# Second attention: 16-bit integer queries and keys in three parts on two engines, absolute peaks ahead of the row maxima

### What is the reference?

```python
def quant_act(x, bit):
    n = 2 ** (bit - 1) - 1
    s = jnp.max(jnp.abs(x)) / n
    xq = jnp.clip(ste_round(x / s), -n - 1, n)
    return (xq * s, s)
def int_softmax(x, s, output_bit=8):
    x_int = x / s
    x_int = x_int - jnp.max(x_int, axis=-1, keepdims=True)
    exp_int, es = _int_exp(x_int, s)
    ...
xq, xs = quant_act(query, 8)
q, _ = quant_linear(xq, xs, wq, bq)
k, _ = quant_linear(xq, xs, wk, bk)
v, _ = quant_linear(xq, xs, wv, bv)
q, qs = quant_act(q, 8)
k, ks_ = quant_act(k, 8)
v, vs = quant_act(v, 8)
q = q * scaling
...
aw = jnp.einsum('ntd,nsd->nts', q, k)
aw, aws = quant_act(aw, 8)
probs, ps = int_softmax(aw, aws, 8)
probs, ps = quant_act(probs, 8)
attn = jnp.einsum('nts,nsd->ntd', probs, v)
attn, as_ = quant_act(attn, 8)
out, _ = quant_linear(attn, as_, wo, bo)
```

### What was edited?

- Queries and keys are rounded to 16-bit integers (`l1_qi`, `l1_ki`) in three parts of 256, 512 and 448 columns. VectorE rounds the first part of both and the second part of the queries, ScalarE the other three; VectorE then makes bf16 of the integers, the keys with the mask of odd and even heads. Scores of a tile wait for the part that the tile lies in, and ScalarE drains the first two tiles between its rounding passes.
- In the loop over the score tiles only the absolute peaks are taken. The row maxima of tiles 0 and 1 are taken while the peak is turned and spread, those of tiles 2 to 9 in the first steps of the softmax, between its constants and its loop.
- The values are rounded to 16-bit integers by ScalarE after it has drained the scores, and VectorE copies them to bf16 in the loop.
- The projection's matmuls wait only for the transposed tiles and for the banks that they use, not for all five ScalarE passes over the transposed tiles.
- GpSimd's unpacking of the last network's weights starts at the projection's first piece, where it had waited for the first score tile, and its last three products wait for the fourth score tile.
- Constants are written earlier, and the product of two scales is moved.

```diff
@@ -1640,13 +1640,15 @@
 
-        def peak(dve, step, which, n):
+        def peak(dve, step, which, n, meanwhile=None):
 
...
             nc.vector.tensor_scalar(peak_diag[0:n, 0:n], ident[0:n, 0:n], peak_row[0:n, 0:1], None, ALU.mult).then_inc(peak_diag_ready.sem, 1)
+            if meanwhile:
+                meanwhile()
             dve.wait_ge(peak_spread.sem, peak_spread.done(i))
@@ -1665,6 +1667,10 @@
         def l1_weights_vector(dve, step, t):
+            if t == 0:
+                for i, value in enumerate((-0.6931, 0.96963238 / C0, 1.0 / C0, -0.5, 0.5)):
+                    nc.vector.memset(sm_const[:, i:i + 1], value)
+                nc.vector.memset(pow_b[:, :], 127.0 * 2.0 ** 23).then_inc(step.sem, step.one())
             if t == 1:
@@ -1719,10 +1725,15 @@
         l1_scored, l1_s_ready, l1_s_peaked = Count("l1_scored"), Count("l1_s_ready"), Count("l1_s_peaked")
+        v_inv_ready, l1_v_quant = Count("v_inv_ready", y_done, PAIRS), Count("l1_v_quant", y_ready, PAIRS)
         CHUNKS = [(0, 512), (512, 512), (1024, TOKENS - 1024)]
...
         PIECE_BANKS = [5, 3, 0, 1, 2, 6, 4]
-        HALVES = [(0, 640), (640, TOKENS - 640)]
+        PARTS = [(0, 256), (256, 512), (768, TOKENS - 768)]
+        PART_OF = [0, 0, 1, 1, 1, 1, 2, 2, 2, 2]
+        l1_qi = ring[:, 1024:2304].bitcast(I16).rearrange("p (c n) -> p c n", c=KD)
+        l1_ki = ring[:, 2304:3584].bitcast(I16).rearrange("p (c n) -> p c n", c=KD)
+        l1_vi = ring[:, 4352:5632].bitcast(I16).rearrange("p (c n) -> p c n", c=KD)
         x_s, q_s, aw_s, x0, bq_i, cq_i = (small[:, i:i + 1] for i in range(6))
...
@@ -1821,11 +1833,37 @@
             nc.vector.reciprocal(small[:, 12:14], small[:, 9:11]).then_inc(qk_inv_ready.sem, 1)
-            for i, (a, n) in enumerate(HALVES):
-                dve.wait_ge(qk_biased.sem, qk_biased.done(2 * i + 1))
+            dve.wait_ge(qk_inv_ready.sem, qk_inv_ready.done(0))
+
+            def quantised(to, which, part):
+                a, n = PARTS[part]
+                nc.vector.tensor_scalar(to[:, :, a:a + n], l1_f[:, 2 * which:2 * which + 2, a:a + n], small[:, 12 + which:13 + which], None,
+                                        ALU.mult).then_inc(step.sem, step.one())
+
+            def keys(part):
+                a, n = PARTS[part]
                 for m in range(2):
-                    nc.vector.tensor_scalar(l1_kb[:, :, m, a:a + n], l1_f[:, 2:4, a:a + n], ROUND, odd_even[:, m:m + 1], ALU.subtract, ALU.mult)
-                nc.vector.tensor_scalar(l1_qb[:, :, a:a + n], l1_f[:, 0:2, a:a + n], ROUND, None, ALU.subtract).then_inc(qk_ready.sem, 1)
+                    w = nc.vector.tensor_scalar(l1_kb[:, :, m, a:a + n], l1_ki[:, :, a:a + n], odd_even[:, m:m + 1], None, ALU.mult)
+                return w
+
+            def queries(part):
+                a, n = PARTS[part]
+                return nc.vector.tensor_copy(l1_qb[:, :, a:a + n], l1_qi[:, :, a:a + n])
+
+            quantised(l1_ki, 1, 0)
+            quantised(l1_qi, 0, 0)
+            dve.wait_ge(step.sem, step.sofar())
+            keys(0)
+            queries(0).then_inc(qk_ready.sem, 1)
+            quantised(l1_qi, 0, 1)
+            dve.wait_ge(step.sem, step.sofar())
+            queries(1)
+            dve.wait_ge(qk_biased.sem, qk_biased.done(0))
+            keys(1).then_inc(qk_ready.sem, 1)
+            nc.vector.tensor_tensor(small[:, 25:26], small[:, 9:10], small[:, 10:11], ALU.mult).then_inc(step.sem, step.one())
+            dve.wait_ge(qk_biased.sem, qk_biased.done(2))
+            keys(2)
+            queries(2).then_inc(qk_ready.sem, 1)
             for i in range(12, 18):
@@ -1845,15 +1883,18 @@
             act.wait_ge(qk_inv_ready.sem, qk_inv_ready.done(0))
-            for a, n in HALVES:
-                for m in (1, 0):
-                    nc.scalar.activation(l1_f[:, 2 * m:2 * m + 2, a:a + n], l1_f[:, 2 * m:2 * m + 2, a:a + n], ACT.Identity,
-                                         bias=round_b[:, :], scale=small[:, 12 + m:13 + m]).then_inc(qk_biased.sem, 1)
+            for m, part in ((1, 1), (1, 2), (0, 2)):
+                a, n = PARTS[part]
+                nc.scalar.activation((l1_qi, l1_ki)[m][:, :, a:a + n], l1_f[:, 2 * m:2 * m + 2, a:a + n], ACT.Copy,
+                                     scale=small[:, 12 + m:13 + m]).then_inc(qk_biased.sem, 1)
+                if part == 2:
+                    score_kept(act, 1 - m)
 
...
             pe.wait_ge(l1_w_ready.sem, l1_w_ready.done(3))
-            pe.wait_ge(l1_xq_ready.sem, l1_xq_ready.done(NT // 2 - 1))
             for i, (m, a, n) in enumerate(PIECES):
+                if i < 7 and PIECE_BANKS[i] in XBANK:
+                    pe.wait_ge(l1_xq_ready.sem, l1_xq_ready.done(XBANK.index(PIECE_BANKS[i])))
                 pe.wait_ge(l1_xT_ready.sem, l1_xT_ready.done(min((a + 511) // (2 * P), NT // 2 - 1)))
@@ -1866,27 +1907,23 @@
 
+        def row_peak(step, t):
+            nc.vector.tensor_reduce(sm_max[:, t, :], by_head(l1_s[:, t, :]), AX.X, ALU.max).then_inc(step.sem, step.one())
+
         def l1_score_vector(dve, step):
...
                 dve.wait_ge(l1_s_ready.sem, l1_s_ready.done(t))
-                nc.vector.tensor_reduce(sm_max[:, t, :], by_head(l1_s[:, t, :]), AX.X, ALU.max).then_inc(step.sem, step.one())
                 nc.vector.tensor_reduce(tile_peak[:, t:t + 1], l1_s[:, t, :], AX.X, ALU.max, apply_absolute_value=True).then_inc(l1_s_peaked.sem, 1)
...
             nc.vector.tensor_reduce(peak_in[:, 0:1], tile_peak[:, :], AX.X, ALU.max).then_inc(peak_cand.sem, 1)
-            peak(dve, step, "scores", 2)
-            nc.vector.tensor_scalar(small[:, 11:12], peaks[:, 1:2], 1.0 / 127.0, None, ALU.mult).then_inc(step.sem, step.one())
-            dve.wait_ge(step.sem, step.sofar())
-            nc.vector.reciprocal(small[:, 14:15], small[:, 11:12]).then_inc(step.sem, step.one())
-            dve.wait_ge(step.sem, step.sofar())
-            nc.vector.tensor_scalar(l1_f[:, 4:6, 0:TOKENS], l1_f[:, 4:6, 0:TOKENS], small[:, 14:15], ROUND, ALU.mult, ALU.add).then_inc(step.sem, step.one())
-            nc.vector.memset(l1_f[:, 4:6, TOKENS:PADDED], ROUND).then_inc(step.sem, step.one())
-            dve.wait_ge(step.sem, step.sofar())
+            row_peak(step, 0)
+            peak(dve, step, "scores", 2, lambda: row_peak(step, 1))
 
...
             for t in range(NT):
-                pe.wait_ge(qk_ready.sem, qk_ready.done(t // 5))
+                pe.wait_ge(qk_ready.sem, qk_ready.done(PART_OF[t]))
                 if t >= 2:
@@ -1899,11 +1936,16 @@
 
+        def score_kept(act, t):
+            act.wait_ge(l1_scored.sem, l1_scored.done(t))
+            nc.scalar.copy(l1_s[:, t, :].rearrange("p (c r x) -> p r c x", c=KD, r=4),
+                           score_banks(t).rearrange("p r (c x) -> p r c x", c=KD)).then_inc(l1_s_ready.sem, 1)
+
         def l1_score_scalar(act):
-            for t in range(NT):
-                act.wait_ge(l1_scored.sem, l1_scored.done(t))
-                nc.scalar.copy(l1_s[:, t, :].rearrange("p (c r x) -> p r c x", c=KD, r=4),
-                               score_banks(t).rearrange("p r (c x) -> p r c x", c=KD)).then_inc(l1_s_ready.sem, 1)
+            for t in range(2, NT):
+                score_kept(act, t)
+            act.wait_ge(v_inv_ready.sem, v_inv_ready.done(0))
+            nc.scalar.activation(l1_vi[:, :, 0:TOKENS], l1_f[:, 4:6, 0:TOKENS], ACT.Copy, scale=small[:, 14:15]).then_inc(l1_v_quant.sem, 1)
 
...
@@ -1948,25 +1990,26 @@
         def l1_softmax_vector(dve, step):
-            nc.vector.memset(sm_const[:, 0:1], -0.6931)
-            nc.vector.memset(sm_const[:, 1:2], 0.96963238 / C0)
-            nc.vector.memset(sm_const[:, 2:3], 1.0 / C0)
-            nc.vector.memset(sm_const[:, 3:4], -0.5)
-            nc.vector.memset(sm_const[:, 4:5], 0.5)
-            nc.vector.memset(pow_b[:, :], 127.0 * 2.0 ** 23).then_inc(step.sem, step.one())
+            def shifts(tiles, op):
+                s = slice(tiles[0], tiles[-1] + 1)
+                if op == 0:
+                    nc.vector.tensor_scalar(sm_shift[:, s, :], sm_max[:, s, :], kq, ROUND, ALU.mult, ALU.add).then_inc(step.sem, step.one())
+                else:
+                    nc.vector.tensor_scalar(sm_shift[:, s, :], sm_shift[:, s, :], ROUND, None, ALU.subtract).then_inc(step.sem, step.one())
+
             nc.vector.reciprocal(small[:, 24:25], peaks[:, 0:1]).then_inc(step.sem, step.one())
-            nc.vector.tensor_tensor(small[:, 25:26], small[:, 9:10], small[:, 10:11], ALU.mult).then_inc(step.sem, step.one())
+            nc.vector.scalar_tensor_tensor(aw_s, peaks[:, 0:1], HD ** -0.5 / 127.0, small[:, 25:26], ALU.mult, ALU.mult).then_inc(step.sem, step.one())
+            nc.vector.tensor_scalar(small[:, 11:12], peaks[:, 1:2], 1.0 / 127.0, None, ALU.mult).then_inc(step.sem, step.one())
             dve.wait_ge(step.sem, step.sofar())
```

(39 more changed lines are left out.)

### Where does the old version spend its time?

One profiled execution on the slowest core, in us unless ns is written; L12 is line 12 of the kernel. 1 busy time (PEld: TensorE's weight loads), 2 busy tenths in 40 slices (PEclk: granted clock), 3 DMA queues, 4 the chain that ended last, 5 costly groups with the idle time before them and its releaser, 6 DMA issues.

```text
span 514.7 us, 9626 instructions
## 1 busy us (share of the span) xinstructions
PE 400.0 (78%) x3584; PEld 286.5 (56%) x3585; DVE 313.2 (61%) x856; ACT 238.3 (46%) x507; POOL 154.0 (30%) x192
## 2 busy tenths in 40 slices
PE   5788876768798989999978983721992247699997
PEld 4566654656587874444544962321441235589996
DVE  2989878888573521222321267678998987546633
ACT  4346554355644411222221115880695767666561
POOL 4388764688420340000000171044010001214310
PEclk9999999898988998999999995755556557999999
DMA  8941111790007023111110136000000000000002
GB/s 282 385 176 21 20 23 22 315 416 11 3 0 277 31 88 102 31 42 43 42 31 22 25 98 251 0 3 1 1 1 0 3 4 2 0 2 0 1 22 76
DMA packets 18513, 36.95 MB, mean 72 GB/s; under 512 B 2424, under 2 KB 14916, under 8 KB 17060
## 3 DMA queue, kind: packets, MB, share of 16 engines
q1 hardware_dynamic: 17540, 33.85, 19.0%
q0 software_dynamic: 928, 2.49, 1.5%
HBM read 29.19 MB, written 5.90 MB: 68 GB/s over the span
## 4 chain that ended last, share of the span: by engine, by line
PE 47%; DVE 23%; ACT 11%; issue 8%; POOL 7%; DMA 2%; SPq 1%; DVEq 0%; ACTq 0%; POOLq 0%
PE psum L1404 9%; PE psum L1406 5%; PE psum L2529 5%; PE psum L2562 3%; PE psum L1444 2%; POOL front L1353 2%; POOL expert_rows L1346 2%; PE psum L2568 2%; PE psum L1036 2%; PE psum L908 2%; ACT experts L1845 1%; PE psum L2546 1%; PE psum L1461 1%; DVE ring L952 1%; PE psum L675 1%
## 5 line engine op out<-in xcount | busy, mean ns | idle before, releaser
L1404 PE MATMUL psum<-experts,ring 128*64 x128 | 46.4, 506 | 0.6 <-ACT ring L1553 0.6
L1405 PE MATMUL psum<-experts,ring 128*64 128x512 f32 (+1 forms) x128 | 46.4, 506 | 0.0
L1205 DVE TENSOR_TENSOR ring<-ring,psum 128x512 f32<-128x512 f32 x13 | 8.9, 688 | 56.1 <-PE psum L1405 34.4
L1353 POOL DMA_INDIRECT front<-expert_results,slot_of x10 | 9.5, 950 | 108.7 <-DMA expert_results<-ring 106.0
L1444 PE MATMUL psum<-front,shared 128*128 128x256 f32 (+1 forms) x160 | 36.0, 380 | 0.0
L1444 PEld LDWEIGHTS psum<-front,shared 128*128 128x128 f32 x160 | 30.3, 197 | 3.5
L2529 PE MATMUL psum<-experts 128*128 128x256 f32 (+1 forms) x120 | 27.5, 372 | 4.6 <-ACT experts L2592 4.6
L1404 PEld LDWEIGHTS psum<-experts,ring 128*64 128x64 f32 x128 | 16.6, 139 | 22.4 <-issue 18.9
L1406 PE MATMUL psum<-experts,ring 128*128 x80 | 28.0, 490 | 1.3 <-issue 1.3
L654 PE MATMUL psum<-experts,ring 128*128 128x256 f32 x108 | 25.1, 382 | 3.5 <-DVE experts L508 1.5
L2529 PEld LDWEIGHTS psum<-experts 128*128 128x128 f32 x120 | 21.8, 190 | 7.6 <-ACT experts L2592 5.4
(11 more groups left out here) (385 smaller groups left out, 1112.4 us busy)
## 6 DMA issues: line engine op xcount, KB each, us to landing
experts<-in_experts SPq DMA_DIRECT2D x8, 1536.0 KB, 12.5
experts<-in_x SPq DMA_DIRECT2D x9, 384.0 KB, 9.0
expert_rows<-zeros SPq DMA_DIRECT2D x1, 1664.0 KB, 14.4
ring<-expert_rows SPq DMA_DIRECT2D x26, 64.0 KB, 2.2
shared<-in_shared SPq DMA_DIRECT2D x1, 1536.0 KB, 18.5
experts<-in_ffn_q SPq DMA_DIRECT2D x1, 1536.0 KB, 6.5
experts<-in_ffn_s SPq DMA_DIRECT2D x1, 1536.0 KB, 9.8
experts<-in_pos_embed SPq DMA_DIRECT2D x1, 1152.0 KB, 9.3
```

The source lines that it names most:

```text
L1353: nc.gpsimd.indirect_dma_start(moved[0:n, t, :], None, ys_dram, bass.IndirectOffsetOnAxis(ap=slot_of[0:n, t:t + 1], axis=0)).then_inc(rows ...
L1404: nc.tensor.matmul(out[0:HALF, :], rows[:, 0:HALF], slot_w(t, block, k, n), **flags)
L1405: return nc.tensor.matmul(out[HALF:P, :], rows[:, HALF:P], own_w(t, block, k, n), **flags)
```

### How long did it take before?

| | value |
|---|---|
| time, median of 3 runs | 515.29 us (513.92 to 517.82) |
| the profiled execution's own time | 516.46 us |
| its span in the trace | 514.7 us |
| TensorE busy | 400.0 us, 78% of the span |
| VectorE busy | 313.2 us, 61% |
| ScalarE busy | 238.3 us, 46% |
| GpSimd busy | 154.0 us, 30% |
| VectorE busy from 345 to 359 us | 13.25 us of 14.00 |
| VectorE busy from 359 to 369 us | 8.38 us of 10.00 |
| VectorE busy from 369 to 399 us | 27.76 us of 30.00 |

### What was expected?

VectorE was taken as the bound. Projection 1.3, quantisation about 3 and peaks 6.0 us put the exchange about 10 us earlier; 2 us leaving and 4.8 entering left about 8, called net 9: 506.3 us, range 503.0 to 510.5.

### Faster or slower?

The edit saved 1.9% of the run time.

The changed kernel takes 504.38 us (median of 10 runs, 500.44 to 509.07); the kernel before, run beside it, takes 513.83 us (10 runs, 510.90 to 517.82). The ratio is 0.981, 95% interval 0.9772 to 0.9849. The medians differ by 9.4 us, and no run of one kernel reaches into the spread of the other. One run of the changed kernel, that of 509.07 us, was disturbed and is left out of the ratio.

A forecast was written before the change was run, and what follows sets the result against it.

The forecast's parts named there:

- The projection: Matmuls start at the second transposed tile, about 2 us earlier; ScalarE becomes the limit; gain counted as 1.3 us.
- Rounding queries and keys to 16-bit integers in three parts: Before the score peaks: no 3.69 us wait, cheap integer reads, three new VectorE passes; VectorE reaches the peaks about 3 us sooner.
- The wait of 3.69 us: Before the query and key casts: VectorE idles 3.69 us until ScalarE's first scaling pass over queries and keys is done.
- The ten reductions fewer in the score loop: Score peaks: ten of 20 VectorE reductions of 0.6 us leave the loop, worth 6.0 us.
- The exchange: Peak exchange of the scores: ends about 10 us earlier, and the LoRA chain with it.
- 2 us of value rounding and constants: Behind the exchange: 1.5 us of value rounding, its wait and the small constants leave VectorE, 2 us.
- 4.8 us of row maxima: Behind the exchange: eight row maxima of 0.6 us enter on VectorE while TensorE is still in the LoRA products.
- the loop 8 us ahead at the column sums: Softmax loop: about 8 us ahead at the point that stood at 369.08 us before.
- The step that failed: Softmax loop to the end: ScalarE, nearly as loaded as VectorE, may keep some of the 8 us; net gain 9 us.
- the wait for the column sums: Start of the softmax loop: TensorE's LoRA products, starting behind the exchange, release VectorE only at 369.08 us.
- The strongest way to the other side: GpSimd's weight passes stretch VectorE's quantisation and the loop gives back the rest: about 516 us; slower by over 1%: 0.03.

### Why was the prediction right, and where its account was not?

The forecast was 506.3 us, 9 us less than before, in a range of 503.0 to 510.5 us; measured were 504.38 us and, against the runs beside it, 9.4 us less. The measure used below is the stretch between two fixed points of the traces, from the first peak exchange of the second attention to its last: 105.9 us before and 95.2 us after, 10.7 us less.

The main cause of the gain is that the peak exchange of the scores comes 11.2 us earlier, counted from the first exchange of the stage. TensorE's LoRA products start behind that exchange, and so does VectorE's list of softmax work. The softmax ends about 34 us after the LoRA products' start: 33.99 us before and 34.47 us after, so that 11.2 us of earlier start become 10.7 us at the end. Two kernels show that TensorE's chain holds the end as well as VectorE's list does. With VectorE, ScalarE and GpSimd left as in the changed kernel and the LoRA products alone started about 5 us later, the stretch grew from 95.2 to 100.2 us. Putting the row maxima back in the score loop made it 100.6 us, although VectorE's loop then began only 1.0 us later. In both, the softmax ended 33.98 us after the LoRA products' start. These sizes rest on one trace each; the medians of the runs are too few and too spread to show them.

The LoRA products fill 27.9 of these 34 us, back to back, at a granted clock of 0.50 (1.2 GHz) before and after. No run shows the chain at the upper level, where it would presumably be shorter and VectorE's list alone the limit.

- The projection, forecast at 1.3 us for not waiting for the last transposed tile, brought 2.0 us in the trace, and 1.9 us were lost when the wait alone was put back. ScalarE's 18 drains start 1.3 us earlier, as forecast, and take 10.76 us where they took 11.43. I had counted ScalarE as the limit at once, but before the change it waited 1.21 us for TensorE's first piece, and TensorE, which gave a piece every 0.86 us at its lower clock where a drain takes 0.6 us, limited the first ones. The second part is not the edit's alone: with the same new projection the drains took 10.76 us in one execution and 11.27 us in another, whose granted clock over that time was 0.76 and not 0.94. The matmuls start 1.5 us earlier, where about 2 us was said.
- Rounding queries and keys to 16-bit integers in three parts was forecast at about 3 us and shows as 3.3 us. Put back alone it cost 2.9 us at the last exponential, 2.6 us in the stretch. A further 0.4 us came from GpSimd, whose unpacking no longer runs beside VectorE's cast: the cast of 1152 elements takes 0.76 us without it and took 1.18 us with it. The wait of 3.69 us that the forecast put down to ScalarE's first scaling pass was for two passes, keys and queries.
- The ten reductions fewer in the score loop were forecast at 6.0 us and measured at 5.9 us. The exchange was forecast about 10 us earlier and came 11.2 us earlier.
- Behind the exchange the forecast let 2 us of value rounding and constants leave, let 4.8 us of row maxima enter, and put the loop 8 us ahead at the column sums; there it was 9.1 us ahead, and 8.5 us at the start of the loop. The first steps behind the exchange gave back 2.7 us, as 4.8 less 2 says.
- The step that failed is the last one, from 8 us ahead in the loop to the end. The forecast said that ScalarE may keep some of the 8 us back, and then called the net gain 9 us, which does not follow from its own terms; that 9 lies so near the measured 9.4 is in part luck. The loop gave 1.6 us more instead. Before the change ScalarE had waited 1.20 us for the last LoRA group, and VectorE's cast of the values fell from 1.48 to 0.82 us, which together would account for it. The forecast named the wait for the column sums but not the one at the end of the same chain, and so did not see that the chain binds at both ends. It also did not see what follows from that: the row maxima cost 0.6 us each on VectorE in either place, and what their move buys is the earlier start of the other engine's work.
- The strongest way to the other side was that GpSimd's weight passes, started earlier, would run beside the new rounding and stretch it. They don't meet: GpSimd works from 318.94 to 326.30 us and again from 333.94 us, and the rounding and casts run from 327.82 to 333.28 us. A kernel with GpSimd's start left where it was, at the first score tile, was not run. An estimate from the traces: before, the unpacking took 11.6 us (341.42 to 352.98); started at 331.2 us, where the first score tile is drained in the changed kernel, it would end at about 342.8 us, 1.5 us before the LoRA products start, so it would not have delayed them but would have run beside VectorE's last casts.

Four parts, each undone alone in the changed kernel, cost 5.4 (row maxima), 2.6 (rounding), 1.9 (projection's wait) and 2.1 us (values) of the stretch, 12.0 us together, where all of them and the move of GpSimd bring 10.7. They overlap because two chains end nearly together: TensorE's LoRA products, with 0.5 us of slack in the changed kernel, and VectorE's own list. Moving the values to ScalarE is worth 2.1 us there. That it would have been worth little in the kernel before, where the LoRA products were the limit, is argued and not shown: there, starting one of six LoRA groups early and copying the bias columns early brought the last exponential 1.9 us forward with VectorE's 2 us still in place, but neither the stretch (106.0 us) nor the time (515.07 us, ratio 1.0007) changed, because TensorE lost 2.0 us in gaps further on that no wait explains.

The size of the total rests on the medians, 9.4 us with an interval of about 7.8 to 11.7 us from the ratio. The 10.7 us are one pair of traces, and the medians can't settle the difference.

On the cheap 16-bit reads the Trainium skill, VectorE: DVE Perf Modes, section "Mode 4×_2P — both tricks at once", says that a one-source operation on packed bf16 data handles four elements a cycle, and its section "Side-by-side: where the cycles go for N=2048 bf16" gives 0.96 GHz with about 150 cycles of start and 8 to fill the pipe. An estimate from that page for 2560 elements is (2560 / 4 + 158) / 0.96 GHz = 0.83 us. This trace has 0.82 us for the cast of 2560 16-bit integers to bf16, against 1.48 us for the cast from floats, so here the integers go at the page's rate for bf16.

### What carries over to other kernels?

When a step ends in an exchange that other engines wait for, put ahead of it only what the exchange needs, and look for the engine that starts behind it: work moved behind the exchange costs the same on its own engine, but all that hangs on the exchange starts earlier. Measure from the start of each waiting chain to the point where the chains meet, and then move the start of one chain alone: if the end follows, that chain binds. A length that stays the same is not enough where both chains start behind the same exchange. From the LoRA products' start to the last exponential it was 34.47 us in three kernels here, in which VectorE's list was the longer one by 0.5 us. Undo the parts one at a time and expect their sum to exceed the whole where two chains end nearly together.

### What did the runs show of the hardware?

GpSimd's elementwise pass slows VectorE's float cast beside it: 1.18 us against 0.76 us for the same 1152 elements. The reductions are not slowed in the same way: in the kernel before they started 0.59 us apart both beside GpSimd's weight passes, which ended at 353 us, and behind them.

TensorE's granted clock stayed at 0.50, its lower level, through 28 us of back-to-back float LoRA products (359.5 to 387.5 us before, 344.2 to 372.2 us after, 28.00 us of 28.00 busy in both), while in the bf16 projection before it the clock rose: 0.72 from 322.7 to 331.8 us before, 0.84 from 317.1 to 325.7 us after. With the same projection code it averaged 0.94 in one execution and 0.76 in another, from 5 to 12 us after the first exchange, and the projection was 0.5 us longer in the second.

TensorE can stand still for 1.5 to 2.3 us in the middle of a list of small matmuls with no wait that the trace shows, three times in one kernel, where the same products before had one gap of 0.7 us. What ran ahead had changed and the products had not, and the cause is open.

The granted clock of the layers ahead differs from one execution to the next: 0.91 and 0.98 from 120 to 175 us in the two profiled executions, which put the second attention 4.1 us apart, with nothing changed ahead of it but where a few constants are written. A change of 10 us in a kernel of 500 us is better read from a stretch between two fixed points than from two spans.
